# Masked attention scores on neighbouring row strips, two units at a time

### Which function is being tuned?

```python
def _L0_attn_ref(x, w_q, w_k, w_v, w_o):          # 32 heads of 16 features
    q, k, v = (proj(w_q), proj(w_k), proj(w_v))
    scores = jnp.einsum('bhqd,bhkd->bhqk', q, k) / jnp.sqrt(jnp.float32(D_K))
    attn = jax.nn.softmax(scores, axis=-1)
    out = jnp.einsum('bhqk,bhkd->bhqd', attn, v)
    out = out.transpose(0, 2, 1, 3).reshape(B, S, HIDDEN)
    return jnp.einsum('bse,oe->bso', out, w_o)

def _L1_xattn_ref(q, k, v, Wq, bq, Wk, bk, Wv, bv, interference, amp, Wo, bo):
    ...                                            # H = 16 heads, M = 4 members, dk = 8
    qh, kh, vh = (interfere(qh), interfere(kh), interfere(vh))
    scores = jnp.einsum('bhqdm,bhkdm->bhqkm', qh, kh) / math.sqrt(dk)
    weights = jax.nn.softmax(scores, axis=3)
    out = jnp.einsum('bhqkm,bhkdm->bhqdm', weights, vh)
    out = jnp.transpose(out, (0, 2, 1, 3, 4)).reshape(b, s, dm)
    return out @ Wo.T + bo

x = _layernorm(x + _L0_attn_ref(x, ...), axis=-1)
...
x = _layernorm(x + _L1_xattn_ref(x, ctx_4096, ctx_4096, ...), axis=-1)
```

### What does the change do?

The queries are kept unmasked (`qT`). The score product of a unit takes only that unit's rows (64 or 32) of queries and keys. TensorE handles two units in a step: both score products follow each other, on neighbouring row strips and into two of now four score banks; then transposes of unit i-2, values of i-3, transposes of i-1, values of i-2. The transposes of the attention output share the score banks, the output projection shares the banks of the values; semaphore counts are filled up so that the rings stay even. The second attention is changed as the first (strips of `EH` = 32 rows, `M1` = 4, `u % 8`).

```diff
-        qz, kT = sb("qz", [P, 2, KT, 2 * P]), sb("kT", [P, KT, 2 * P])
+        qT, kT = sb("qT", [P, KT, 2 * P]), sb("kT", [P, KT, 2 * P])
...
-        ring_s = Ring(banks[0:2], sem("s_filled"), sem("s_freed"), list(range(NU)) + pair("x"), pair("x"))
-        ring_o = Ring(banks[2:4], pv_done, sem("o_freed"), range(4))
+        SPARE, SKIPPED = 2, 2
+        ring_s = Ring(banks[0:4], sem("s_filled"), sem("s_freed"), list(range(NU)) + pair("x", "attn"),
+                      list(range(SPARE)) + pair("x"))
+        out_filled = sem("out_filled")
+        ring_o = Ring(banks[6:8], out_filled, sem("o_freed"), list(range(4)) + pair("out"))
...
-        ring_v = Ring(banks[6:8], sem("v_filled"), sem("v_freed"), pair("attn", "out"))
...
-                nc.gpsimd.memset(qz[:, :, :, :], 0.0).then_inc(set_up, 1)
...
-                        for r in range(2):
-                            rows = slice(64 * r, 64 * r + 64)
-                            ins = nc.scalar.activation(
-                                qz[rows, r, 2 * half:2 * half + 2, :].rearrange("p k n -> p (k n)"), bank[rows, :], ACT.Copy)
-                        ins.then_inc(ring_a.freed, 1)
+                        nc.scalar.activation(qT[:, 2 * half:2 * half + 2, :].rearrange("p k n -> p (k n)"),
+                                             bank[:, :], ACT.Copy).then_inc(ring_a.freed, 1)
...
-                    for i in range(NU + 3):
+                    def scores(i):
+                        j, u = divmod(i, 8)
+                        e, r = divmod(u, 2)
+                        rows, toks = slice(64 * r, 64 * r + 64), slice(j * P, (j + 1) * P)
+                        nc.tensor.matmul(ring_s.value(it, i)[1][:, :].rearrange("p (h k) -> p h k", h=4),
+                                         qT[rows, e, toks], km[rows, :, e, toks], start=True, stop=True)\
+                            .then_inc(ring_s.filled, 1)
+
+                    def turn(n):
+                        pe.wait_ge(probs_ready, nth(it, NU, n, 2))
+                        transposes(probs[:, n % 2], ring_a, it, n)
+
+                    def values(n):
+                        j, u = divmod(n, 8)
+                        if u % 4 == 0:
+                            ring_o.to_fill(pe, it, n // 4)
+                        bank_o = ring_o.tiles[n // 4 % 2]
+                        ring_a.wait_taken(pe, it, n)
+                        for h in range(4):
+                            c0 = (4 * (u % 4) + h) * (DK0 + 1)
+                            ins = nc.tensor.matmul(bank_o[:, c0:c0 + DK0 + 1], probsT[:, n % 2, h * P:(h + 1) * P],
+                                                   va[:, j, 4 * u + h], start=True, stop=True)
+                        ins.then_inc(pv_done, 1)
+
+                    for i in range(0, NU + 4, 2):
                         if i < NU:
-                            j, u = divmod(i, 8)
-                            e, r = divmod(u, 2)
-                            bank = ring_s.to_fill(pe, it, i)
-                            nc.tensor.matmul(bank[:, :].rearrange("p (h k) -> p h k", h=4),
-                                             qz[:, r, e, j * P:(j + 1) * P], km[:, :, e, j * P:(j + 1) * P],
-                                             start=True, stop=True).then_inc(ring_s.filled, 1)
-                        if 2 <= i < NU + 2:
-                            pe.wait_ge(probs_ready, nth(it, NU, i - 2, 2))
-                            transposes(probs[:, i % 2], ring_a, it, i - 2)
-                        if i == NU + 1:
-                            enter_next()
-                        if i >= 3:
-                            n = i - 3
...
+                            ring_s.to_fill(pe, it, i + 1)
+                            scores(i)
+                            scores(i + 1)
+                        if 2 <= i <= NU:
+                            turn(i - 2)
+                        if 4 <= i:
+                            values(i - 3)
+                        if 2 <= i <= NU:
+                            turn(i - 1)
+                            if i == NU:
+                                enter_next()
+                            values(i - 2)
                     project_next()
                     for j in range(2):
                         ring_o.wait_taken(pe, it, 2 * j + 1)
-                        transposes(attn[:, j], ring_v, it, ("attn", j))
+                        transposes(attn[:, j], ring_s, it, ("attn", j))
```

More of the change, by code:

```diff
@@ L310, in attention0, with run @@
         pair = lambda *names: [(n, j) for n in names for j in range(2)]
-        ring_s = Ring(banks[0:2], sem("s_filled"), sem("s_freed"), list(range(NU)) + pair("x"), pair("x"))
-        ring_o = Ring(banks[2:4], pv_done, sem("o_freed"), range(4))
+        SPARE, SKIPPED = 2, 2
[3 more added lines that the diff above has]
+        ring_o = Ring(banks[6:8], out_filled, sem("o_freed"), list(range(4)) + pair("out"))
         ring_a = Ring(banks[4:6], sem("a_filled"), sem("a_freed"), list(range(NU)) + pair("k", "q", "v"),
                       pair("k", "q", "v"))
-        ring_v = Ring(banks[6:8], sem("v_filled"), sem("v_freed"), pair("attn", "out"))
         LINKS = NU + 4
-        def run(eng, enter, project, attend):
+        def run(eng, enter, project, attend, last_enter=lambda: None, last_project=lambda: None):
             with eng.Fori(0, PAIRS - 1) as it:
                 attend(it, lambda: enter(it, it + 1), lambda: project(it, it + 1))
-            attend(PAIRS - 1, lambda: None, lambda: None)
+            attend(PAIRS - 1, last_enter, last_project)
         with nc.Block() as block:
@@ L394, in attend @@
                     for j in range(2):
-                        high(oh, ring_v.to_read(act, it, ("attn", j)), j, attn_hi)
+                        high(oh, ring_s.to_read(act, it, ("attn", j)), j, attn_hi)
                 enter(None, 0)
@@ L400, in _ @@
                     nc.scalar.activation(wh[name][:, :, :], raw[i][:, :, :], ACT.Copy).then_inc(w_hi, 1)
-                act.wait_ge(set_up, 2)
+                act.wait_ge(set_up, 1)
                 project(None, 0)
@@ L406, in _ @@
             def _(dve):
-                for ring in (ring_s, ring_o, ring_v):
-                    dve.sem_inc(ring.freed, 2)
+                dve.sem_inc(ring_s.freed, 4 + SPARE)
+                dve.sem_inc(ring_o.freed, 2)
                 dve.sem_inc(pv_done, 2)
@@ L449, in attend @@
                         if isinstance(it, int) and 2 <= i < 2 * PAIRS:
-                            ring_v.wait_taken(dve, it - 1, ("out", 1))
+                            ring_o.wait_taken(dve, it - 1, ("out", 1))
                             norm.gather(dve, i - 2)
@@ L465, in attend @@
                     for j in range(2):
-                        bank = ring_v.to_read(dve, it, ("attn", j))
+                        bank = ring_s.to_read(dve, it, ("attn", j))
                         dve.wait_ge(attn_hi, nth(it, 2, j))
-                        low(ol, oh, bank, j, ring_v)
+                        low(ol, oh, bank, j, ring_s)
                     dve.wait_ge(res_in, 16)
                     for j in range(2):
-                        bank = ring_v.to_read(dve, it, ("out", j))
+                        dve.wait_ge(out_filled, nth(it, 2, j))
+                        bank = ring_o.tiles[j]
                         row = norm.row(it * 2 + j)
-                        nc.vector.tensor_tensor(row, bank[:, :], row, ALU.add).then_inc(ring_v.freed, 1)
+                        nc.vector.tensor_tensor(row, bank[:, :], row, ALU.add).then_inc(ring_o.freed, 1)
                     if isinstance(it, int):
                         for j in range(2):
-                            ring_v.wait_taken(dve, it, ("out", j))
+                            ring_o.wait_taken(dve, it, ("out", j))
                             norm.gather(dve, it * 2 + j)
@@ L483, in _ @@
                 project(None, 0)
-                run(dve, enter, project, attend)
+                run(dve, enter, project, attend, last_project=lambda: dve.sem_inc(ring_s.freed, SKIPPED))
             @block.tensor
             def _(pe):
+                pe.sem_inc(ring_s.filled, SPARE)
                 def transposes(src, ring, it, use):
@@ L525, in attend @@
                     pe.wait_ge(ring_a.freed, nth(it, NU + 6, 5, 2))
-                    for i in range(NU + 3):
-                        if i < NU:
-                            j, u = divmod(i, 8)
-                            e, r = divmod(u, 2)
-                            bank = ring_s.to_fill(pe, it, i)
-                            nc.tensor.matmul(bank[:, :].rearrange("p (h k) -> p h k", h=4),
-                                             qz[:, r, e, j * P:(j + 1) * P], km[:, :, e, j * P:(j + 1) * P],
-                                             start=True, stop=True).then_inc(ring_s.filled, 1)
-                        if 2 <= i < NU + 2:
-                            pe.wait_ge(probs_ready, nth(it, NU, i - 2, 2))
```

(79 more changed lines are left out.)

### What does the profiler show before the change?

One profiled execution on the slowest core, in us unless ns is written; L12 is line 12 of the kernel. 1 busy time (PEld: TensorE's weight loads), 2 busy tenths in 40 slices (PEclk: granted clock), 3 DMA queues, 4 the chain that ended last, 5 costly groups with the idle time before them and its releaser, 6 DMA issues. The chain is left out here.

```text
span 2348.3 us, 40167 instructions
## 1 busy us (share of the span) xinstructions
PE 2218.0 (94%) x12992; PEld 1786.1 (76%) x12992; DVE 1599.1 (68%) x2358; ACT 1188.1 (51%) x1703; POOL 880.2 (37%) x583
## 2 busy tenths in 40 slices
PE   7999877999999999999999999999997799999987
PEld 6777666778878878878878877878876678777766
DVE  5445666886686686687687687687685665656567
ACT  4444423574574574574474475475473255545541
POOL 0000012484484484485385385385284100000001
PEclk9999888999999999999999999999998899999988
DMA  3000011111011011011011011011010200010000
GB/s 126 9 18 0 20 39 64 51 55 37 28 55 37 28 55 37 28 55 37 28 55 37 27 53 39 19 53 39 15 52 1 94 1 10 0 40 0 1 1 37
DMA packets 39422, 80.96 MB, mean 34 GB/s; under 512 B 8713, under 2 KB 10377, under 8 KB 39369
## 3 DMA queue, kind: packets, MB, share of 16 engines
q1 hardware_dynamic: 39288, 80.01, 10.1%
q0 software_dynamic: 80, 0.26, 0.0%
HBM read 77.37 MB, written 2.88 MB: 34 GB/s over the span
## 5 line engine op out<-in xcount | busy, mean ns | idle before, releaser
L1308 DVE SCALAR_TENSOR_TENSOR m_conv<-m_x,m_par,m_conv 128x508 f32<-128x508 f32 (+2 forms) x384 | 283.7, 739 | 26.0 <-ACT m_conv L1176 3.9
L1394 DVE TENSOR_TENSOR m_decay<-m_decay,m_cb 128x1024 f32<-128x1024 f32 x128 | 226.3, 1768 | 69.7 <-ACT m_decay L1252 69.7
L1149 POOL TENSOR_TENSOR m_yg<-m_yg,m_gate 128x512 f32 (+1 forms) x128 | 220.5, 1723 | 127.8 <-DVE m_yg L1413 86.0
L222 PE MATMUL m_x<-m_x_high,m_wih 128*128 128x512 f32 x512 | 221.0, 432 | 4.4 <-DVE m_conv L1308 4.4
L1422 DVE TENSOR_TENSOR m_ygl<-m_yg,m_ygh 128x512 fp32r<-128x512 f32 x128 | 88.9, 695 | 180.7 <-ACT m_ygh L1169 179.9
L1252 ACT ACTIVATE m_decay<-m_decay 128x1024 f32<-128x1024 f32 x128 | 135.9, 1062 | 144.6 <-DVE m_decay L1403 139.1
L1122 POOL TENSOR_TENSOR m_wil<-m_raw_in,m_wih 128x1024 fp32r<-128x1024 f32 x64 | 206.6, 3228 | 0.0
L222 PE MATMUL m_y<-m_woh,m_ygh 128*128 128x512 f32 x512 | 202.7, 396 | 2.0 <-DVE m_ygl L1422 1.4
L1169 ACT ACTIVATE m_ygh<-m_yg 128x512 fp32r<-128x512 f32 x128 | 80.5, 629 | 241.8 <-PE m_y L222 233.1
L222 PE MATMUL m_x<-m_x_high,m_wil 128*128 128x512 f32 x512 | 201.6, 394 | 0.0
L222 PE MATMUL m_x<-m_x_low,m_wih 128*128 128x512 f32 x512 | 200.2, 391 | 0.0
(11 more groups left out here) (369 smaller groups left out, 5396.2 us busy)
## 6 DMA issues: line engine op xcount, KB each, us to landing
m_raw_in<-in_w_chunks SPq DMA_DIRECT2D x64, 512.0 KB, 3.3
m_raw_out<-in_w_out SPq DMA_DIRECT2D x64, 256.0 KB, 3.5
a_raw<-in_w_attn SPq DMA_DIRECT2D x4, 1024.0 KB, 9.5
m_raw_bc<-in_w_bc SPq DMA_DIRECT2D x8, 512.0 KB, 4.5
a_xin<-in_x SPq DMA_DIRECT2D x4, 512.0 KB, 3.5
res<-in_x SPq DMA_DIRECT2D x1, 2048.0 KB, 17.5
l_cin<-in_ctx SPq DMA_DIRECT2D x8, 256.0 KB, 2.6
m_diff_s<-cs_parts SPq DMA_DIRECT2D x128, 6.0 KB
```

The costliest lines, as they stand in the source:

```text
L222: ins = nc.tensor.matmul(out, a, b, start=first and k == 0 and m == 0, stop=last and k == n - 1 and m == 2)
L1149: nc.gpsimd.tensor_tensor(y, y, gate[:, i, half], ALU.mult).then_inc(gated, 1)
L1308: ins = nc.vector.scalar_tensor_tensor(out=acc[:, :, d:], in0=bank[:, :, :P - d], scalar=taps(TAPS - 1 - d), in1=acc[:, :, d:], op0=ALU.mu ...
L1394: nc.vector.tensor_tensor(decay[:, half], decay[:, half], cb[:, 4 * half:4 * half + 4, :].rearrange("p b l -> p (b l)").unsqueeze(1) .to_b ...
```

### How fast was the old version?

| | |
|---|---|
| time, median of 3 runs | 2347.45 us (2347.08 to 2347.71) |
| the profiled execution, time / span | 2350.0 us / 2348.3 us |
| TensorE matmul busy | 2218.0 us (94%), granted clock 0.972 |
| VectorE busy | 1599.1 us (68%) |
| ScalarE busy | 1188.1 us (51%) |
| TensorE in the first attention, 35 to 256 us | 214.34 us busy of 221 |
| VectorE's maximum and subtraction of one unit, either attention | 0.69 us each |

### What was predicted before the run?

The prediction took TensorE to bound both attentions: about 84 pairs gaining 0.65 us each make 55 us, less some 7 us for new waits, giving 2299 us, range 2280 to 2333.

### Did it help?

Change in run time: +6.9%.

| | before | changed |
|---|---|---|
| time, median | 2347.26 us (4 runs, 2346.50 to 2347.71) | 2536.22 us (4 runs, 2494.92 to 2552.10) |
| ratio | | 1.069, 95% interval 1.059 to 1.080 |
| span of the profiled execution | 2348.3 us | 2550.4 us |
| mean granted clock of TensorE | 0.972 | 0.866 |

The kernel became slower by 7 to 8%, where a gain of 2% had been forecast. The four runs differ by more than 2% among themselves, and their spans go with their mean clocks: 2492.6 us at 0.887, 2521.9 at 0.876, 2545.7 at 0.867, 2550.4 at 0.866.

What follows compares the result with a forecast made beforehand.

Steps and rivals of the forecast that it cites:

- two products on neighbouring strips run side by side: Float32 score products of a pair, both attentions: run at once on different row strips, 0.95 us a pair and not 1.90.
- The fallback: Weaker case for the scores: TensorE starts matmul records strictly in order, 1.42 us a pair, some 20 us gained, 2327 us.
- The gain of a pair at the full clock: Each pair of units in the attentions: 0.95 us of score product saved less 0.3 for strips, leaving 0.65 us.
- going into strips and out: Around each pair's score products: 0.11 us behind the strips, as much on entry, some for weights; estimated 0.3 us a pair.
- about 84 of 96 pairs gain this: Both attentions: all pairs gain except one or two starting each of eight loop turns; 55 us in all.
- VectorE and ScalarE would not stand in the way: Steady part of the attentions: TensorE is the bottleneck; VectorE waits for scores 93 times, TensorE's scores for VectorE 4 times.
- new waits and the shorter evictions would hardly matter: Attentions: new waits for two units' probabilities give back some 7 us; shorter ScalarE evictions and a memset lie off the path.
- The strongest case for slower: Float32 strips do not overlap, 0.3 us a pair is pure loss: 29 us, 2376 us; chance of slower overall 0.05.

### Why was the prediction wrong?

**The main cause.** With score products over 64 or 32 rows instead of 128, TensorE's granted clock falls to half during the scores: in every turn of the second attention (0.59 over its scores) and for parts of the first (0.77). Every TensorE operation in such a stretch, changed or not, then takes about twice as long. With only that in the kernel (old order, old banks, one product at a time, unmasked queries) it took 2774 us against 2348, at a granted clock of 0.50 in the scores. With all of the change but that (new order and banks, products over all rows with masked queries) it took 2347.4 us at 0.99. With all of the change the median was 2536 us: a pair of units takes 7.02 us at the halved clock instead of 4.40 before. Why fewer rows lower the clock the runs do not show; they show that it takes nothing else.

**That two products on neighbouring strips run side by side** was forecast from another pair of products in the kernel, and was right, in float32 too. At the full clock the scores of a pair on strips hold 1.05 us (2297.88 to 2298.93, in the run with the starts of the turns filled), against 1.80 us for two over all rows. The fallback, in which strict order lets only half of them overlap, was wrong. The Trainium skill, "TensorE: Matmul & The Clock Gate", Part 3, says that products on different row groups overlap in the array; the trace agrees (1.05 us for two).

**The gain of a pair at the full clock** was put at 0.65 us, 0.95 for the product saved less 0.3 for going into strips and out. Measured: 4.34 us with full rows, 3.71 with strips (5.23 less 1.52 of added products), 0.63 us. In the first attention, where no work had been added, pairs of the changed kernel at the full clock took 3.72 us. The gain came in two parts: 0.75 us saved from the start of the scores to the start of the transposes, where 0.95 had been counted, and 0.12 given back behind that, where the forecast had 0.3 for going in and out. Both terms were too large, and part of the nearly exact difference is that these errors cancel. "TensorEngine Tiling (Array Packing)" in the Trainium skill, under Tiling Modes, says that a change of mode drains TensorE; the trace shows no drain as such, but the 0.12 us fits one.

**That about 84 of 96 pairs gain this, and the end moves by as much** is the step that failed. Every duration in that sum was read from rows at a granted clock of 1.00, and the sum took for granted that the clock would stay there. What kept it there in the kernel before was the very work that the change takes out. Masked queries make products in which most rows are zeros, and these look like waste; but with them put back and all else left as changed, the clock stood at 0.99 again. The saving of 0.63 us a pair was real, but in most pairs it was collected at half the clock, which costs such a pair 3.3 us (7.02 less 3.71).

**That VectorE and ScalarE would not stand in the way** held: they wait for TensorE more than before, VectorE for the scores of the second attention 209.7 us in all instead of 64.3. **That new waits and the shorter evictions would hardly matter** held: the new order with full rows was the same as before, ratio 0.9995 (0.9985 to 1.0004).

**The strongest case for slower** was that the strips would not overlap, at 2376 us. It was the wrong one, and even so 160 us short. No rival priced the clock, though the profile before has a granted clock for every slice, with the attentions at 1.00 and the stages behind the first and ahead of the second at 0.84 and 0.82, and so shows that it can't be taken for granted.

**The counter-proof.** Useless products over all 128 rows, added to each pair of the changed kernel, made it faster: 2471 us against 2536, with the clock over the second attention at 0.91. With half as many, the second attention stayed at 0.59, as with none, and the kernel took 2579 us. So full-row work in sufficient amount brings the clock back, while TensorE's busy time, 8.00 of 8.00 us at either clock, says nothing of it. That the clock follows how much of the array is at work is the reading that fits all runs; no run varied the rows step by step. The first attention does not grade as the second does: its clock was 0.94 with half of the added products and 0.85 with all of them, because a whole turn was lost there.

**What stays open.** How much work over how many rows the clock needs was not measured, nor whether a leaner mixture (strips in the first attention only, say) would gain. By the full-clock figures the changed kernel would take about 2347 - 84 x 0.63 = 2294 us; that is an estimate, and no run held the clock throughout. What comes nearest is the run with 12 full-row products of 128 columns added at the start of each turn, where TensorE had been idle for 1.5 and 0.7 us in the first attention and 2.3 and 0.7 in the second (2484 us, one run). In the second attention the clock fell in every turn all the same, so the idle time is not needed for it. In the first it stayed at 1.00 through three turns of scores, and the second turn took 33.7 us from its first score (92.90) to the next projections (126.58), where the kernel before took 37.0 (97.25 to 134.20), so that its eight pairs gained 3.3 us. The forecast gain does appear, in the main, where the clock holds. Whether the filled idle time or the added full-row work held it there is open.

### What carries over to other kernels?

Before a TensorE-bound stretch is made leaner by taking rows out of its products, ask whether the clock will stand it: a product with masked rows costs no more time than a narrow one by itself (1.10 us for one, against 1.13 for two narrow ones side by side), and it may be what holds the full clock. When such a change comes out slower, look first at the granted clock of the stretch and at operations that the change did not touch; if they take double, it is the clock and not a wait. A cheap test tells it before more is built: the old kernel with narrow products alone, in the old order.

### What did the runs show of the hardware that was not expected?

- TensorE without a gap, 8.00 of 8.00 us busy, ran at half its clock for over 100 us at a time in the second attention of the changed kernel, from shortly after a turn's first scores until they were done.
- Fewer rows alone suffice for that: with the same columns, order and number of products the kernel went from 2348 to 2774 us, and the scores ran at a granted clock of 0.50.
- Adding 1.52 us of useless full-row work to pairs of 3.71 us (half as much in the first attention) made the whole kernel 65 us faster than without it.
- With 64 rows the clock is not settled by the program: in one execution of the changed kernel it fell at the start of each turn of the first attention, came back in the middle of the scores in two of the four, and stayed low in the others. The time of the changed kernel ranged from 2495 to 2552 us, where that of the kernel before lay between 2346.3 and 2351.7 us in all its runs.
